# Relation stage of a graph stack: the row gather of each step issued ahead of the table look-ups

## The chip, the cores and the metric

The kernel runs on one core of a Trainium2 chip. The metric is the device time of one execution in microseconds (us). A core has five engines, each with an instruction queue of its own: TensorE (PE in the profile; PEld is its weight load), VectorE (DVE), ScalarE (ACT), GpSimd (POOL) and SyncE (SP, which here only starts transfers and waits for them). Sixteen DMA engines move data between memory and the core. POOL's transfers go out on DMA queue q0, SP's on q1.

## The reference

Four graph layers with residual connections on 1250 nodes of 768 features and 20000 edges. The second layer is a relational one with 34 edge types:

```
seg  = edge_type * n + dst
agg  = segment_sum(x[src], seg);  cnt = segment_sum(1, seg)
mean = agg / max(cnt, 1)                        # per relation and node
h1   = einsum('rni,rio->no', mean, W_rel) + x @ W_root + b_rgcn
xw   = h1 @ W_gcn;  out = segment_sum(xw[src] * norm, dst) + xw * dinv^2 + b_gcn
```

Each of the 34 relations has its own 768 x 768 matrix. All results are float32.

## The kernel before, in words

The layers run one after another on the core. This case is about the **relation stage**, which stands in the profile between about 565 and 1591 us.

For the relational layer the kernel lists, for every relation, the nodes that send an edge of it, packs them into chunks of 128 nodes (here 136 chunks, four to a relation), multiplies each chunk's rows by the relation's matrix, and stores the products in a table `messages` in memory. The next stage gathers from that table once for every edge, scaled by one over the count.

One chunk goes through the engines like this. POOL copies the chunk's node list into a column of `stage` (`place`, line 677) and gathers the 128 rows from `h_table` with an indirect DMA into one of four buffers of a ring (`gather`, line 681, RING = 4). DVE copies the landed rows into a fixed tile (`copy_rows`, line 1489), PE transposes them (line 1577), ACT and DVE split them into a high and a low part (lines 998 and 1493), PE multiplies (line 1586), ACT brings the product out (`rel_out`, line 992), and SP stores it to `messages` (`store`, lines 547 to 554) and waits until it has landed. Between the stores SP also loads the matrix of the relation after the next, in six pieces, waiting for earlier ones (`next_matrix`, lines 556 to 565). At the start of each relation ACT and DVE split the matrix just loaded (lines 987 and 1501).

The order is kept by counting semaphores. Those of this case:

- `R.addr`: POOL's `place` is done. `R.copied`: DVE's copies so far; step c of POOL waits until it is c before it gathers chunk c + 3, since that gather overwrites the buffer of chunk c - 1.
- `R.got[k]`: the gather into ring buffer k has landed. `R.ready`: POOL tells DVE that one more chunk may be copied; in step c it waits for the landing of chunk c + 2 and then raises it.
- `R.col_addr`, `R.col_got`, `R.col_kept`: keys copied, look-ups landed, results kept, of the look-ups described next.

In the same loop POOL also prepares the next stage. For every column of 128 edges it looks up two numbers per edge: the row of `messages` (from `slot_table`) and the weight (from `inv_table`). `look_up(m)` issues both as indirect DMAs of one number per partition (line 692). A round of four steps handles five columns: `take_keys` copies five columns of keys (line 687) and, after all ten look-ups have landed, `keep` writes the results back (line 697). Nothing in the relation stage reads those results; the sum stage behind it does.

After the loop a short loop handles the columns that are left (here one), and POOL raises `R.stored` when its part is done and all copies are made. SP and DVE wait for that before the sum stage. Then POOL waits for the last store and begins to gather from `messages` (line 786).

POOL executes its instructions in order: in each step, what stands behind a wait of POOL starts no earlier than the wait ends.

Of the kernel before, what the change touches and what calls it, by code (L numbers as in the profile page):

```python
# [173 lines left out]
def gnn_stack(nc, A, out):  # L174
# [25 lines left out]
    PER = RING + 1  # L200
# [15 lines left out]
    with ExitStack() as ctx:  # L216
# [3 lines left out]
        def sem(name):  # L220
            return ctx.enter_context(nc.semaphore(name))
# [144 lines left out]
        turn_taken = sem("turn_taken")  # L366
# [11 lines left out]
        R = RelSems(sem)  # L378
# [60 lines left out]
        def _(sp):  # L439
# [33 lines left out]
            def residual_tiles(n):  # L473
# [6 lines left out]
                def one(t, u, more, _):  # L480
                    xtile = x_place(n, u)
                    if more or n in S:
                        sp.wait_ge(g.xout, 16 * t)
                        if n != "L3":
                            sp.wait_ge(g.norm, t)
                    if n in S:
                        sp.dma_start(xtile, x_state[ds(t * P, P), :]).then_inc(g.xin, 16)
                    elif more:
                        sp.dma_start(x_place(n, 1 - u), x_state[ds(t * P + P, P), :]).then_inc(x_land[1 - u], 16)
                    sp.wait_ge(g.xadd, t + 1)  # L490
                    if n != "L3":
                        sp.dma_start(x_state[ds(t * P, P), :], xtile).then_inc(g.xout, 16)
                    elif more:
                        sp.dma_start(out[ds(t * P, P), :], xtile).then_inc(g.xout, 16)
                    else:
                        sp.dma_start(out[t * P:N, :], xtile[0:LASTROWS, :]).then_inc(g.xout, 16)
                    if n == "L0b":

                        sp.wait_ge(g.table, 16 * t)
                        sp.wait_ge(g.act, t + 1)  # L500
                        sp.dma_start(h_table[ds(t * P, P), :], tile_rows(h_act, t)).then_inc(g.table, 16)
# [116 lines left out]
        def _(pool):  # L618
# [55 lines left out]
            def place(c, k):  # L674

                at = pool.value_load(chunk_pos[0:1, ds(c, 1)], min_val=0, max_val=NT * NR - 1)
                pool.tensor_copy(stage[:, k:k + 1], node_list[:, ds(at, 1)]).then_inc(R.addr, 1)

            def gather(k):

                pool.indirect_dma_start(out=x_ring[:, k, :], out_offset=None, in_=h_table,  # L681
                                        in_offset=bass.IndirectOffsetOnAxis(stage[:, k:k + 1], 0)).then_inc(R.got[k], 16)
# [3 lines left out]
            def take_keys(j, n):  # L686
                pool.tensor_copy(key_at[:, :, 0:n], keys[:, :, ds(j, n)]).then_inc(R.col_addr, 1)

            def look_up(m):

                for a, tab in enumerate((slot_table, inv_table.bitcast(I32))):
                    pool.indirect_dma_start(out=found[:, a, m:m + 1], out_offset=None, in_=tab,  # L692
                                            in_offset=bass.IndirectOffsetOnAxis(key_at[:, a, m:m + 1], 0))\
                        .then_inc(R.col_got, 16)

            def keep(j, n):
                pool.tensor_copy(keys[:, :, ds(j, n)], found[:, :, 0:n]).then_inc(R.col_kept, 1)
# [16 lines left out]
            with pool.Fori(0, fours) as i:  # L714
                for k in range(RING):
                    c = RING * i + k
                    ahead, near = (k + RING - 1) % RING, (k + RING - 2) % RING
                    place(c + (RING - 1), ahead)
                    if k == 0:
                        pool.wait_ge(R.col_addr, i + 1)  # L720
                        pool.sem_inc(turn_taken, 1)
                    for m in ((0,), (1,), (2,), (3, 4))[k]:
                        if m > 0:
                            pool.wait_ge(R.col_got, 32 * PER * i + 32 * m)
                            pool.sem_inc(turn_taken, 1)
                        look_up(m)

                    pool.wait_ge(R.addr, c + RING)
                    pool.sem_inc(turn_taken, 1)
                    pool.wait_ge(R.copied, c)  # L730
                    pool.sem_inc(turn_taken, 1)
                    gather(ahead)

                    pool.wait_ge(R.got[near], 16 * i + (16 if k < 2 else 32))
                    pool.sem_inc(R.ready, 1)
                    if k == RING - 1:
                        pool.wait_ge(R.col_got, 32 * PER * i + 32 * PER)
                        pool.sem_inc(turn_taken, 1)
                        keep(PER * i, PER)
                        take_keys(PER * i + PER, PER)  # L740
# [50 lines left out]
        def _(act):  # L791
# [17 lines left out]
            def transform(n):  # L809
                s = T[n]  # L810
                turn_high(s, s.first, False)

                def one(t, u, more, _):
                    if more:
                        turn_high(s, t + (s.first + 1), True)
                    act.wait_ge(s.mm, KG * t + KG * (s.first + 1))
                    act.activation(halves(tile_rows(xw[:, 0, :, 0:D], t)), acc_out(u), ACT.Copy,
                                   scale=dinv[:, ds(t, 1)] if n not in S else 1.0).then_inc(s.ohigh, 1)
                    if n in S:

                        act.wait_ge(S[n].kept, t + 1)
                        act.wait_ge(S[n].best, 2 * t)
                        for k in range(2):
                            act.activation(pen[:, k, :], adj[:, ds(t, 1), k * (NP // 2):(k + 1) * (NP // 2)]
                                           .rearrange("p a n -> p (a n)"), ACT.Relu,
                                           bias=consts[:, 1:2], scale=-FAR).then_inc(S[n].pen, 1)
                tile_pairs(act, one)
# [18 lines left out]
            def agg_gcn(n, following=None):  # L846
                g = G[n]

                def high(t, busy):
                    counts_high(g, t, busy)  # L850
                if n != "L0a":
                    high(0, False)
                    if following:
                        split_high(w_no[following], 0, T[n].mm, KG * T[n].last)

                def one(t, u, more, _):
                    if more:
                        high(t + 1, True)
                    if n == "L0a" and isinstance(t, int) and t == 0:
                        split_high(w_no[following], 0, T[n].mm, KG * T[n].last)  # L860
                    if n != "L3":
                        root_and_relu(g, t, n in RESID)
                if n == "L0a":
                    for t in range(NT):
                        one(t, t % 2, t < NT - 1, True)
                else:
                    tile_pairs(act, one)
# [959 lines left out]
```

## Time and profile before

| what | value |
|---|---|
| three runs | 2691.71 us median, 2673.84 to 2701.95 |
| the profiled execution's own time | 2691.74 us |
| its span in the profile | 2689.9 us |
| mean granted TensorE clock | 0.96 |
| PE busy over the span | 2339.3 us (87%) |
| POOL busy over the span | 954.8 us (35%) |
| relation stage | about 565 to 1591 us, 1026 us |

The shares over the whole span mix stages with different limits. The relation stage has to be read by itself: which engine is busy in it, what each engine's idle time waits for, and the chain of work that ends it last. A line of the chain names what the next piece of work was released by; "SPq" is SP's own queue.

### The profile page before, as it was taken

To read this page: it belongs to the slowest core of one execution; us is meant where nothing else is said; L and a number is where in the kernel's file an instruction comes from. 1 tells how busy PE (TensorE), PEld (TensorE's weight loads), DVE (VectorE), ACT (ScalarE), POOL (GpSimd) and SP (SyncE) were. 2 spreads that over 40 slices of the span, in tenths; PEclk is the share of its full clock that TensorE was granted. 3 is DMA by queue.
4 is the path that set the end of the run, shared out by engine and by line. 5 is a ranking of instruction groups with operands and counts; after the bars stand their busy time and mean duration, and the time that the engine had idled before them with its cause. 6 is when DMAs were issued, how large, how long until landed. Compare 5 with 4: busy or idle time off the path is not lost.

```text
span 2689.9 us, 50504 instructions
## 1 busy us (share of the span) xinstructions
PE 2339.3 (87%) x13014; PEld 2175.2 (81%) x13015; DVE 1508.6 (56%) x2625; ACT 1068.5 (40%) x1833; POOL 954.8 (35%) x1138
## 2 busy tenths in 40 slices
PE   3777889879999999999999986778798979978899
PEld 1455789879999999999999974667698879978899
DVE  6655578644433443344334437777546776677534
ACT  3212422324333433343334435555332355356421
POOL 4766100025555555555555547776200000000000
PEclk9999999989999999999999998999899989989899
DMA  6000115355555555555555557777502010011102
GB/s 218 8 0 0 49 51 198 132 182 182 182 199 182 181 175 182 197 183 176 188 192 181 175 180 238 233 236 221 173 12 94 24 41 0 12 59 59 47 12 104
DMA packets 121823, 347.21 MB, mean 129 GB/s; under 512 B 30391, under 2 KB 31371, under 8 KB 121717
## 3 DMA queue, kind: packets, MB, share of 16 engines
q1 hardware_dynamic: 79973, 219.37, 23.4%
q0 software_dynamic: 41808, 127.32, 16.0%
q8 instruction: 22, 0.36, 0.1%
q14 instruction: 20, 0.16, 0.0%
HBM read 258.18 MB, written 92.26 MB: 130 GB/s over the span
## 4 chain that ended last, share of the span: by engine, by line
PE 38%; DMA 21%; issue 17%; DVE 11%; SPq 6%; ACT 3%; DVEq 2%; POOL 1%; POOLq 0%; ACTq 0%
PE ps L1586 17%; PE ps L1655 13%; DMA messages<-land 11%; DMA land<-in_L_gnn_W_rel 7%; PE ps L1721 4%; SPq L550 2%; DMA land<-messages,stage 2%; PE ps L1577 2%; PE ps L1795 2%; DVE xw L1544 1%; SPq L564 1%; DVE h_act L1155 1%; POOL land L786 1%; DVE land L1168 1%; SPq L573 1%
## 5 line engine op out<-in xcount | busy, mean ns | idle before, releaser
L1586 PE MATMUL ps<-w_a,h_t 128*128 128x384 f32 x4968 | 923.8, 342 | 11.0 <-issue 4.7
L1586 PEld LDWEIGHTS ps<-w_a,h_t 128*128 128x128 f32 x4968 | 874.9, 192 | 22.0 <-issue 14.1
L1493 DVE TENSOR_TENSOR h_t<-ps,h_t 128x256 fp32r<-128x256 f32 x408 | 172.3, 422 | 584.3 <-ACT h_t L998 448.0
L1655 PE MATMUL ps<-xw,agg_w 128*128 128x384 f32 x2500 | 462.1, 345 | 40.6 <-DVE agg_w L1177 29.8
L1655 PEld LDWEIGHTS ps<-xw,agg_w 128*128 128x128 f32 x2500 | 448.8, 193 | 50.3 <-issue 43.8
L1586 PE MATMUL ps<-xw,h_t 128*128 128x384 f32 x2448 | 457.5, 344 | 1.4 <-DVE h_t L1493 1.2
L1586 PEld LDWEIGHTS ps<-xw,h_t 128*128 128x128 f32 x2448 | 432.9, 190 | 4.1 <-issue 4.1
L998 ACT ACTIVATE h_t<-ps 128x256 fp32r<-128x256 f32 x408 | 156.8, 384 | 537.4 <-PE ps L1586 361.3
L692 POOL DMA_INDIRECT stage<-slot_table,stage x171 | 180.3, 1055 | 208.8 <-DMA stage<-inv_table,stage 155.1
L1577 PE MATMUL ps<-ident,land 128*128 128x128 f32 x1176 | 168.3, 281 | 87.7 <-DVE land L1079 35.7
L786 POOL DMA_INDIRECT land<-messages,stage x184 | 216.9, 1179 | 76.7 <-issue 44.6
L1795 PE MATMUL ps<-xw,agg_w 128*128 x736 | 181.1, 381 | 69.3 <-DVE xw L1544 48.3
L1577 PEld LDWEIGHTS ps<-ident,land 128*128 128x128 f32 x1176 | 142.4, 144 | 105.1 <-DVE h_t L1493 43.7
L1034 ACT ACTIVATE xw<-land,table x184 | 170.3, 936 | 143.5 <-SPq L588 80.4
L1795 PEld LDWEIGHTS ps<-xw,agg_w 128*128 128x128 f32 x736 | 133.7, 205 | 113.9 <-issue 113.5
L681 POOL DMA_INDIRECT h_act<-h_table,stage x139 | 141.7, 1019 | 231.7 <-DVE land L1489 100.0
L1544 DVE SCALAR_TENSOR_TENSOR xw<-land,table,xw x184 | 186.7, 1015 | 44.6 <-ACT xw L1034 27.9
L692 POOL DMA_INDIRECT stage<-inv_table,stage x171 | 177.9, 1040 | 58.8 <-issue 58.8
L657 POOL DMA_INDIRECT marks<-ones,stage x157 | 162.7, 1037 | 76.2 <-issue 47.6
L806 ACT ACTIVATE h_t<-ps 128x256 fp32r<-128x256 f32 x153 | 58.7, 385 | 244.2 <-PE ps L1586 171.4
L1721 PE MATMUL ps<-land 128*128 128x512 bf16 x552 | 116.9, 363 | 42.4 <-DVE land L1337 34.5
L992 ACT ACTIVATE land<-ps x136 | 110.8, 815 | 71.2 <-SPq L553 35.2
(226 smaller groups left out, 2191.3 us busy)
## 6 DMA issues: line engine op xcount, KB each, us to landing
land<-in_L_gnn_W_rel SPq DMA_DIRECT2D x198, 384.0 KB
messages<-land SPq DMA_DIRECT2D x136, 384.0 KB
land<-x_state SPq DMA_DIRECT2D x40, 384.0 KB, 3.1
messages<-land SPq DMA_DIRECT2D x9, 1536.0 KB, 17.0
land<-in_L_gnn_W SPq DMA_DIRECT2D x10, 1152.0 KB
x_state<-land SPq DMA_DIRECT2D x30, 384.0 KB, 2.3
adj<-x_state SPq DMA_DIRECT2D x10, 384.0 KB
h_act<-x_state SPq DMA_DIRECT2D x1, 3840.0 KB
```

Of the source, the lines that this page charges most:

```text
L657: pool.indirect_dma_start(out=marks[k], out_offset=bass.IndirectOffsetOnAxis(stage[:, 4 * u + k:4 * u + k + 1], 0), in_=ones[:, 0:1], in_o ...
L692: pool.indirect_dma_start(out=found[:, a, m:m + 1], out_offset=None, in_=tab, in_offset=bass.IndirectOffsetOnAxis(key_at[:, a, m:m + 1], 0))\
L786: pool.indirect_dma_start(out=y_ring[:, b, :], out_offset=None, in_=messages, in_offset=bass.IndirectOffsetOnAxis(stage[:, b:b + 1], 0)).t ...
L998: act.activation(h_t[:, 0, 2 * g:2 * g + 2, :], turn_group(g).rearrange("p (k n) -> p k n", k=2), ACT.Copy)\
L1034: act.activation(part(0, q, k), landed(q, k), ACT.Copy, scale=edge_weight[:, ds(j, 1)]).then_inc(Q.yhigh, 1)
L1493: dve.tensor_tensor(h_t[:, 1, 2 * g:2 * g + 2, :], turn_group(g).rearrange("p (k n) -> p k n", k=2), h_t[:, 0, 2 * g:2 * g + 2, :].bitcast ...
L1544: dve.scalar_tensor_tensor(part(1, q, k), landed(q, k), edge_weight[:, ds(j, 1)], part(0, q, k).bitcast(F32), ALU.mult, ALU.subtract).then ...
L1577: ins = pe.transpose(turn_out(k), tile[:, k * P:(k + 1) * P], ident[:])
L1586: ins = pe.matmul(acc(h), h_t[:, a, k, :], w[:, b, k, h * HF:(h + 1) * HF], start=(k == 0 and a == 0 and b == 0), stop=(stop and k == KB - ...
L1655: ins = pe.matmul(ps[:, 2 + 2 * u + h, 0:wide], at, xw[:, c, b, h * HF:h * HF + wide], start=first, stop=last, skip_group_check=True)
L1721: ins = pe.matmul(ps_flat[:, lo:hi], oh[:, k, 0:P], oh[:, k, P + lo:P + hi], start=False, stop=True, skip_group_check=True)
L1795: ins = pe.matmul(rel_acc(t)(h), agg_w[:, 0, k, :], part(b, q, k)[:, h * HF:(h + 1) * HF], start=False, stop=True, skip_group_check=True)
```

## The change

In each step of POOL's loop the row gather, its two waits and the `ready` signal now stand in front of the look-ups. The look-ups of a round are spread over its four steps as two columns, one, two and none, instead of one, one, one and two; and there are two waits on landed look-ups within a round where there were four (the fifth, ahead of `keep`, stays). The numbers of look-ups, gathers and copies are the same.

```
-                    if k == 0:
-                        pool.wait_ge(R.col_addr, i + 1)
-                        pool.sem_inc(turn_taken, 1)
-                    for m in ((0,), (1,), (2,), (3, 4))[k]:
-                        if m > 0:
-                            pool.wait_ge(R.col_got, 32 * PER * i + 32 * m)
-                            pool.sem_inc(turn_taken, 1)
-                        look_up(m)
-
                     pool.wait_ge(R.addr, c + RING)
                     pool.sem_inc(turn_taken, 1)
                     pool.wait_ge(R.copied, c)
                     pool.sem_inc(turn_taken, 1)
                     gather(ahead)

                     pool.wait_ge(R.got[near], 16 * i + (16 if k < 2 else 32))
                     pool.sem_inc(R.ready, 1)
+                    if k == 0:
+                        pool.wait_ge(R.col_addr, i + 1)
+                        pool.sem_inc(turn_taken, 1)
+                    if k == 1:
+                        pool.wait_ge(R.col_got, 32 * PER * i + 64)
+                        pool.sem_inc(turn_taken, 1)
+                    if k == 2:
+                        pool.wait_ge(R.col_got, 32 * PER * i + 96)
+                        pool.sem_inc(turn_taken, 1)
+                    for m in ((0, 1), (2,), (3, 4), ())[k]:
+                        look_up(m)
                     if k == RING - 1:
                         pool.wait_ge(R.col_got, 32 * PER * i + 32 * PER)
                         pool.sem_inc(turn_taken, 1)
```

## Rows read from the trace of the kernel before

**Rows 1.** Relation stage: length; PE, PEld, DVE, ACT, POOL busy us; clock; DMA share; GB/s.
```profile
565.00:1591.00 1026.00, 976.32 (x5718) 957.65 (x5718) 420.07 (x753) 410.33 (x751) 543.65 (x687) 0.98 0.57 183
```

**Rows 2.** The chain that ended last, relation stage alone, by line.
```profile
by line: DMA messages<-land 27.8%; issue 26.8%; DMA land<-in_L_gnn_W_rel 19.3%; PE ps L1586 7.5%; SPq L550 5.5%; SPq L564 2.8%; SPq L573 1.5%; SPq L400 1.4%; SPq L569 1.3%; SPq L399 1.2%; PE ps L1577 0.9%; DMA land<-in_L_gnn_W_root 0.9%; DM
```

**Rows 3.** What SP's queue waited for in the stage: us in total, times, longest.
```profile
SPq L553 <- DMA messages<-land: 276.4, 90, 6.2
SPq L562 <- DMA land<-in_L_gnn_W_rel: 139.1, 90, 3.2
```

**Rows 4.** Groups by line, relation stage: count | busy, mean ns | idle before, releasers.
```profile
L692 POOL DMA_INDIRECT stage<-slot_table,stage x171 | 180.3, 1055 | 208.8 <-DMA stage<-inv_table,stage 155.1 <-issue 52.8 <-POOL stage L687 0.8
L692 POOL DMA_INDIRECT stage<-inv_table,stage x171 | 177.9, 1040 | 58.8 <-issue 58.8
...
L681 POOL DMA_INDIRECT h_act<-h_table,stage x139 | 141.7, 1019 | 231.7 <-DVE land L1489 100.0 <-DMA h_table<-h_act 80.7 <-issue 31.9
...
L1489 DVE COPY land<-h_act 128x768 f32 (+1 forms) x137 | 78.7, 574 | 0.0
```

**Rows 5.** What PE waited for around the stage: us in total, times, longest.
```profile
PE ps L1577 <- DVE land L1489: 35.7, 25, 2.7
PE ps L1577 <- DVE land L1505: 14.5, 1, 14.5
```

**Rows 6.** The gathers of line 681, first until 860 us, then from 860 us.
```profile
L681 POOL DMA_INDIRECT h_act<-h_table,stage x43: 950/957/1717, 565.7 to 852.6; - x43
...
L681 POOL DMA_INDIRECT h_act<-h_table,stage x96: 948/954/1724, 860.8 to 1578.9; - x96
...
  DVE land L1489: 100.0, 39
```

**Rows 7.** Timeline of POOL and DVE, late part: start, us, engine, line, operation [idle before].
```profile
902.28 0.56 DVE L1489 COPY land<-h_act 128x768 f32 x1
903.69 0.95 POOL L681 DMA_INDIRECT h_act<-h_table,stage  x1 [3.20 <-DMA h_act<-h_table,stage]
...
910.14 1.23 POOL L692 DMA_INDIRECT stage<-slot_table,stage  x1 [2.68 <-DMA stage<-inv_table,stage]
910.71 0.55 DVE L1489 COPY land<-h_act 128x768 f32 x1
...
913.25 0.95 POOL L681 DMA_INDIRECT h_act<-h_table,stage  x1 [0.30 <-issue]
```

**Rows 8.** Timeline of POOL and DVE, early part, where gather and copy stand closest.
```profile
656.64 0.95 POOL L681 DMA_INDIRECT h_act<-h_table,stage  x1 [0.30 <-issue]
...
664.53 1.52 POOL L681 DMA_INDIRECT h_act<-h_table,stage  x1 [0.30 <-issue]
...
669.56 0.61 DVE L1489 COPY land<-h_act 128x768 f32 x1
```

**Rows 9.** The chain in order of time: the first gather and three stores (start, us).
```profile
565.65 4.89 DMA h_act<-h_table,stage
...
897.50 6.06 DMA messages<-land
...
904.98 4.01 DMA messages<-land
...
909.87 2.32 DMA messages<-land
```

**Rows 10.** Timeline of SP: where three of the matrix loads begin.
```profile
588.42 1.38 SPq L564 DMA_DIRECT2D land<-in_L_gnn_W_rel  x2
...
859.21 8.78 SPq L564 DMA_DIRECT2D land<-in_L_gnn_W_rel  x6
...
1484.27 10.28 SPq L564 DMA_DIRECT2D land<-in_L_gnn_W_rel  x6
```

**Rows 11.** Timeline at the stage's end: the last results kept, the next stage's first POOL row.
```profile
1589.68 0.19 POOL L697 COPY table<-stage 128x2 int32 x1 [2.44 <-DMA stage<-inv_table,stage]
...
1595.38 0.19 POOL L773 COPY stage<-table 128x4 int32 x1 [5.52 <-issue]
```

## The prediction

> **What bounds the kernel now.** The change touches one loop of POOL, so I read the relation stage by itself: first the busy times, then the chain that ended last, then the waits of SP, POOL and PE, and last the timeline of POOL against DVE's copies.
>
> The stage lasts 1026 us; PE is busy in 976.3 of them and POOL in 543.7 [rows 1]. All that a better order of other engines' work could give back is PE's idle time, 1026 - 976.3 = 49.7 us. POOL is about half busy.
>
> The chain runs mostly through DMA landings: the stores of `messages` hold 27.8% and the matrix loads 19.3% of the stage, with further shares of SP's own instructions; no POOL line is among the lines shown [rows 2]. SP waits 276.4 us for stores to land and 139.1 us for loads [rows 3]. SP's serial queue of stores and loads, hardly slower or faster than PE, sets the pace. A gather matters to the end only in two ways: if DVE has to wait for its rows, or if its packets slow a transfer that SP waits for.
>
> The first does not happen. DVE's 137 copies in the loop have 0.0 us of idle time before them [rows 4]. PE does wait 35.7 us for 25 of these copies [rows 5], but such a copy is late because DVE and ACT were busy or held up, not because rows were missing: its own idle entry is zero. On the other side POOL waits for the copies: 100.0 us [rows 4].
>
> That 100.0 us has two parts in time. Of the first 43 gathers none waits for a copy, of the 96 from 860 us on 39 do [rows 6]. POOL starts the stage behind and needs 290 us to draw level. From there a gather starts soon after the copy that frees its buffer: that copy ends at 902.28 + 0.56 = 902.84 and the gather starts at 903.69, 0.85 us later [rows 7]. Level or behind, rows are early: in the tightest place I found after the first copies, the gather at 656.64 belongs to the copy at 669.56, and the gather after it, behind which `ready` is sent, starts at 664.53 [rows 8]. The first gather of the stage landed 4.89 us after its start, with two others on the way [rows 9]; by that the rows of 656.64 were there at about 661.5, and DVE came 8 us later.
>
> **The change part by part.** The sum starts from the profiled execution, 2691.74 us (span 2689.9), which is within 0.1 us of the median, 2691.71.
>
> *What really moves.* POOL's order is a ring, so I write out both. Before, with L for a column's look-ups and G for a gather with its `ready`: L0 G0 L1 G1 L2 G2 L3 L4 G3 keep. After: G0 L0 L1 G1 L2 G2 L3 L4 G3 keep. In the sequence only L0 changes places with G0. Columns 1, 2, 3 and 4 stand just where they stood. The title of the change sounds larger than that.
>
> *Waits removed.* Column 1 no longer waits for column 0, nor column 4 for column 3, twice in each of 34 rounds. Column 4's wait is 2.68 us in the round shown [rows 7], so about 34 x 2.7 = 92 us of POOL's 155.1 us of waiting for look-ups [rows 4] go; column 1's wait had G0 before it and is worth little. All of it lies beside DVE's and PE's work: 0 us on the path.
>
> *The gather G3 earlier.* At 913.25 it starts 1.99 us after its copy ended (910.71 + 0.55), 1.14 us more than the 0.85 above [rows 7]. This lateness goes: 1.1 us a round, on a gather with several us in hand: 0 us. *G0 earlier*: the two look-up DMAs ahead of it take 1.055 + 1.040 us [rows 4] and two gaps of some 0.3; where POOL is behind, G0 starts 2.7 us earlier, where it is level it can only gain what it was behind its copy. On the path again 0 us.
>
> *The wait for `got` ahead of the look-ups, and `place` just ahead of its gather.* Before, L0's issue stood between G3 and the step that waits for G3's landing; now that wait can hold L0 back, at most the 4.89 us of a landing [rows 9] less what `keep` and G0 take. Queued behind it are L0, L1 and G1. POOL's budget: its work is 543.7 / 34 = 16 us a round; with the issue gaps (14 DMAs x 0.3 = 4.2 us) and all waits for look-ups left as they are (155.1 / 34 = 4.6 us) that is 24.8 us, and 29.8 us stand against it (below). So 0 us. If this cover were gone, POOL would fall behind by the difference in each round, and only after the several us in hand were spent would DVE wait.
>
> *Catching up.* POOL now saves 2.7 us a round and more, so it draws level within three or four rounds, not ten. Has lateness a price? Nine relations begin between 588.42 and 859.21, with POOL behind: 270.79 / 9 = 30.09 us each. Twenty-one begin from there to 1484.27, with POOL level: 625.06 / 21 = 29.76 [rows 10]. The difference, 0.33 us for each of about six relations that change over, is 2 us. I book -2 to -3 us, though it may be chance.
>
> *Contention of transfers, the unknown.* The trace doesn't show the new phases. A store took 2.32 us at 909.87, and 4.01 us at 904.98, 1.3 us behind the start of a gather [rows 7, 9]. So a meeting costs up to 1.7 us of SP's time. Bounds: each of 34 rounds has two gathers that move; if one of them in every round newly met a store it is +34 x 1.7 = +58 us, if one in every round stopped meeting one -58 us, cut to -50 by PE's idle time. I take 0, because the comparison of the two stretches is the nearest row: gathers that lay at quite another phase changed a relation by 0.33 us, 11 us over all 34.
>
> *The end and the start.* The last results are kept at 1589.68, and POOL's next row is at 1595.38, behind the last store's landing [rows 11]: more than 5 us of cover, and the last round's look-ups come no later than before. The start up to the first copies is untouched: 0 us.
>
> Sum: 2691.74 - 3 = **2689 us**.
>
> **The rivals.** *Slower by collisions.* With POOL level, a gather starts at a fixed 0.85 us after a copy, so if that phase is a bad one it is bad in every round. Place: SP's wait for a store. Price: 1.7 us a meeting. It decides from 27 / 1.7 = 16 new meetings on, one in every second round; at one a round the time is 2691 + 58 = 2750, at two rounds in three 2730. For it: DMA landings are most of the chain [rows 2]. Against it: two thirds of the stage run at that phase already, and not slower [rows 10]. The Trainium skill, "DMA: Bandwidth & Descriptors", section "Queues, rings and completion order", says that a DMA engine takes turns between the queues that have work for it, a packet at a time; by that rule an earlier gather on q0 takes turns from a store on q1, and this rival's time would come out if the moved gathers meet stores. The pair of stores above agrees with it.
>
> *Faster by fewer collisions.* The same price the other way: one meeting less in every second round gives -29 us, 2662; the floor is 2691 - 50 = 2641. For it: the early relations are the slower ones. Against it: the difference is only 0.33 us a relation.
>
> *Nothing reaches the transfers at all.* L0 is 256 single numbers a round and the gathers hardly move once POOL is level; then even the 3 us are missing: 2692, within my "same".
>
> **How the numbers follow.** This kernel's three runs span 2673.84 to 2701.95, so about 1% (27 us) is what a measurement can tell from no change. Forecast together with the last rival: 0.78. Faster: 0.13. Slower: 0.09. The forecast's own range is the spread of the runs, 2674 to 2704. For 8 in 10 it reaches down to the faster rival's 2662 and up to a third of the slower one's price (20 of 58 us, 2712).
>
> **What would show it.** After the change: POOL's 155.1 us of waiting for look-ups falls to 70 or less; more than 39 gathers wait for a copy, from well before 860 us; copies still have no idle time before them; PE busy time in the stage unchanged and the stage within 1000 to 1050 us. If copies show idle time, the claim that rows are early is wrong. If SP's 276.4 us of waiting for stores moves by more than 25 us and the stage with it, the contention term was the one that mattered, and the sign says which rival.

## The result and the profile after

The changed kernel takes 2708.49 us (median of 18 runs, 2690.85 to 2720.9) where the kernel before takes 2685.46 us (18 runs, 2660.77 to 2704.98). The ratio is 1.0088, interval [1.0062, 1.0113]: some 23 us **slower**, where I forecast a gain of 3. That lies inside the wide range I stated (2662 to 2712), above the narrow one (2674 to 2704), and on the other side of no change. It is less than the 27 us that I had called the limit of what a measurement can tell, but with 18 runs of each the interval leaves 1 out.

The profiled execution of the changed kernel (2691.57 us, span 2689.8) is one of its fastest and hides the loss. So I also read a second one of the same program on another chip (named *after_again* below, 2759.03 us, the slowest of its six there), and state from both what they share. First the relation stage of the first, columns as in [rows 1], then its chain by line as in [rows 2]:

```profile
565.00:1591.00 1026.00, 968.30 (x5725) 946.90 (x5725) 427.56 (x756) 414.67 (x754) 552.80 (x687) 0.99 0.56 184
```

```profile
by line: PE ps L1588 65.1%; issue 12.4%; PE ps L1579 8.6%; DMA land<-in_L_gnn_W_rel 2.3%; DVE land L1491 2.3%; DMA messages<-land 2.1%; ACT h_t L1000 1.5%; ACT w_a L989 0.9%; DVE w_a L1503 0.7%; DVE h_t L1495 0.6%; another core or an unknow
```

The chain that went through stores and matrix loads before [rows 2] now goes through PE's products. (Lines below POOL's block stand two lower than before: the copy is L1491, the transposes L1579, the products L1588, the high part L1000.) Next, what SP, POOL and PE waited for in that stretch (us in total, times, longest), and the copies' group:

```profile
SPq L553 <- DMA messages<-land: 215.1, 85, 6.3
...
POOL h_act L681 <- DVE land L1491: 226.0, 68, 6.3
...
POOL h_act L681 <- DMA stage<-inv_table,stage: 49.8, 27, 3.3
...
PE ps L1579 <- DVE land L1491: 45.6, 43, 2.1
...
L1491 DVE COPY land<-h_act 128x768 f32 (+1 forms) x137 | 77.6, 566 | 0.0
```

POOL's wait for look-ups ahead of another look-up, 155.1 us in [rows 4], is down to 6.0, and 49.8 us now end with a look-up ahead of a gather; its wait for DVE's copies is up from 100.0 [rows 4] to 226.0. SP waits 61 us less for stores than in [rows 3], yet the stage is no shorter. The copies still have no idle time before them, and still PE waits for more of them: 43 where [rows 5] had 25, 45.6 us in place of 35.7. The clock hides most of these 10 us: between 600 and 1540 us the granted clock was at the lower of its two levels, 1.2 GHz, for 27 us of the execution before and for 10 us of this one, in short stretches that came soon after PE had waited some 2 us. So PE is busy for 8.0 us less (968.3 for 976.3) with the same products. In the second execution the same rows, over its longer stage (586 to 1665 us), say it louder:

```profile
SPq L553 <- DMA messages<-land: 200.4, 83, 4.8
...
POOL h_act L681 <- DVE land L1491: 307.6, 87, 4.7
...
PE ps L1579 <- DVE land L1491: 79.6, 57, 2.2
```

What such a wait looks like, in the timeline of the second execution (start, us, engine, line, operation, idle before):

```profile
918.71 0.56 DVE L1491 COPY land<-h_act 128x768 f32 x1
...
920.12 0.97 POOL L681 DMA_INDIRECT h_act<-h_table,stage  x1 [4.64 <-DVE land L1491]
...
920.21 0.38 ACT L1000 ACTIVATE h_t<-ps 128x256 fp32r<-128x256 f32 x1 [1.10 <-PE ps L1579]
...
920.29 6.51 PE L1588 MATMUL ps<-w_a,h_t 128*128 128x384 f32 x36
...
921.39 0.95 POOL L692 DMA_INDIRECT stage<-slot_table,stage  x1 [0.30 <-issue]
...
922.67 0.39 ACT L1000 ACTIVATE h_t<-ps 128x256 fp32r<-128x256 f32 x1 [2.08 <-PE ps L1588]
...
925.16 0.95 POOL L692 DMA_INDIRECT stage<-inv_table,stage  x1 [0.30 <-issue]
...
927.35 0.38 ACT L1000 ACTIVATE h_t<-ps 128x256 fp32r<-128x256 f32 x1 [4.29 <-PE ps L1588]
...
928.16 0.56 DVE L1491 COPY land<-h_act 128x768 f32 x1
928.85 0.87 PE L1579 MATMUL ps<-ident,land 128*128 128x128 f32 x6 [2.04 <-DVE land L1491]
...
929.57 0.97 POOL L681 DMA_INDIRECT h_act<-h_table,stage  x1 [3.25 <-DVE land L1491]
```

The gather at 920.12 starts 0.85 us after the copy's end (918.71 + 0.56); four look-up DMAs follow without a break. PE's 36 products run from 920.29 in three groups of twelve, each of which raises PE's count and so frees a part of `h_t` that ACT fills again. ACT's second instruction follows 2.46 us after the first, the third only 4.68 us after that, though its wait, by the code, is for the second group, whose last product ends at 924.72 in the trace. DVE's low part and the copy follow ACT, PE runs dry for 2.04 us, and POOL, which waits for that copy, starts its next step 0.85 us behind it. I call an instruction of ACT's line L1000 that starts over 1 us after everything it waits for has ended a *late count*, and matched all 408 of the stage with what they wait for: 4 and 15 late ones in two executions before, 48 and 63 in two after. The ends of matmuls are modelled, so by them alone PE might have finished late. The trace's records of the count itself speak against that: the second group's count is recorded at 927.27, 2.55 us behind the modelled end, and the third group's at 927.40, only 0.13 us later, though the starts of that group's twelve products are spread over 1.9 us. PE had gone on, and the count arrived late. The next count is recorded less than 0.5 us behind for 27 of the 63 late counts of the second execution and for 14 of the 48 of the first, and for 0 and 3 in the two executions before.

### The profile page after: what moved, and what is told of

The parts are those of the page before. It is cut to its first block, busy times and chain, and to the rows that moved or that the text cites. A ratio compares the mean times of both kernels' runs of the same rounds, so it can differ in the third digit from the quotient of the medians.

```text
span 2689.8 us, 50368 instructions
## 1 busy us (share of the span) xinstructions
PE 2336.6 (87%) x13014; PEld 2176.0 (81%) x13015; DVE 1515.2 (56%) x2625; ACT 1070.3 (40%) x1833; POOL 968.6 (36%) x1138
## 4 chain that ended last, share of the span: by engine, by line
PE 64%; DVE 12%; issue 11%; DMA 5%; ACT 4%; DVEq 2%; POOL 1%; ACTq 0%; SPq 0%; POOLq 0%; another core or an unknown queue 0%
PE ps L1588 39%; PE ps L1657 13%; PE ps L1579 5%; PE ps L1723 4%; DMA land<-messages,stage 2%; PE ps L1797 2%; DVE xw L1546 1%; DMA land<-in_L_gnn_W_rel 1%; DVE h_act L1157 1%; DVE land L1491 1%; DMA messages<-land 1%; DVE land L1170 1%; POOL land L788 1%; ACT h_t L1000 1%; ACT land L878 1%
## 5 line engine op out<-in xcount | busy, mean ns | idle before, releaser
L1588 PE MATMUL ps<-w_a,h_t 128*128 128x384 f32 x4968 | 916.8, 341 | 10.5 <-issue 4.7
L1588 PEld LDWEIGHTS ps<-w_a,h_t 128*128 128x128 f32 x4968 | 868.5, 190 | 20.6 <-issue 13.1
L1657 PEld LDWEIGHTS ps<-xw,agg_w 128*128 128x128 f32 x2500 | 455.0, 195 | 49.5 <-issue 43.5
L1495 DVE TENSOR_TENSOR h_t<-ps,h_t 128x256 fp32r<-128x256 f32 x408 | 172.2, 423 | 554.9 <-ACT h_t L1000 364.5
L1588 PE MATMUL ps<-xw,h_t 128*128 128x384 f32 x2448 | 452.8, 341 | 0.3 <-issue 0.3
L1588 PEld LDWEIGHTS ps<-xw,h_t 128*128 128x128 f32 x2448 | 430.0, 188 | 0.6 <-issue 0.6
L1000 ACT ACTIVATE h_t<-ps 128x256 fp32r<-128x256 f32 x408 | 156.3, 384 | 587.6 <-PE ps L1588 388.9
L681 POOL DMA_INDIRECT h_act<-h_table,stage x139 | 152.3, 1096 | 402.1 <-DVE land L1491 226.0
L1579 PE MATMUL ps<-ident,land 128*128 128x128 f32 x1176 | 169.5, 282 | 96.8 <-DVE land L1491 45.6
L1579 PEld LDWEIGHTS ps<-ident,land 128*128 128x128 f32 x1176 | 140.9, 144 | 120.1 <-issue 56.6
L1797 PEld LDWEIGHTS ps<-xw,agg_w 128*128 128x128 f32 x736 | 139.4, 212 | 105.0 <-issue 104.8
L1723 PE MATMUL ps<-land 128*128 128x512 bf16 x552 | 115.6, 360 | 42.3 <-DVE land L1339 35.7
L1074 DVE TENSOR_TENSOR h_t<-ps,h_t 128x256 fp32r<-128x256 f32 x183 | 73.1, 420 | 116.6 <-ACT h_t L808 115.4
```

Source lines behind the costliest of these rows:

```text
L1000: act.activation(h_t[:, 0, 2 * g:2 * g + 2, :], turn_group(g).rearrange("p (k n) -> p k n", k=2), ACT.Copy)\
L1495: dve.tensor_tensor(h_t[:, 1, 2 * g:2 * g + 2, :], turn_group(g).rearrange("p (k n) -> p k n", k=2), h_t[:, 0, 2 * g:2 * g + 2, :].bitcast ...
L1579: ins = pe.transpose(turn_out(k), tile[:, k * P:(k + 1) * P], ident[:])
L1588: ins = pe.matmul(acc(h), h_t[:, a, k, :], w[:, b, k, h * HF:(h + 1) * HF], start=(k == 0 and a == 0 and b == 0), stop=(stop and k == KB - ...
L1657: ins = pe.matmul(ps[:, 2 + 2 * u + h, 0:wide], at, xw[:, c, b, h * HF:h * HF + wide], start=first, stop=last, skip_group_check=True)
L1723: ins = pe.matmul(ps_flat[:, lo:hi], oh[:, k, 0:P], oh[:, k, P + lo:P + hi], start=False, stop=True, skip_group_check=True)
```

## The experiments

All ratios are to the kernel before, timed on the same chip; the profile's rows are of one execution of each. The table sets each kernel beside three rows of its profile: POOL's wait for the copies and PE's wait for the copies (line pairs L681 <- copy and transposes <- copy, in the window 600 to 1560 us) and PE's busy time in the 940 us from 600 to 1540.

| kernel | ratio [interval] | POOL waits for copies, us / times | PE waits for copies, us | PE busy of 940 us |
|---|---|---|---|---|
| half_slow | 0.9856 [0.9818, 0.9894] | 11.2 / 8 | 8.1 | 930.4 |
| gap_short | 0.9883 [0.9846, 0.9921] | 29.3 / 11 | 12.1 | 923.8 |
| spread_again | 0.9903 [0.9867, 0.9939] | 8.6 / 8 | 20.3 | 917.7 |
| pause_behind | 0.9913 [0.9878, 0.9948] | 42.7 / 22 | 13.6 | 922.7 |
| gap_short_again | 0.9919 [0.9889, 0.9949] | 44.6 / 21 | 13.4 | 923.8 |
| spread | 0.996 [0.9931, 0.9988] | 12.1 / 12 | 28.5 | 907.8 |
| before_spread | 0.9997 [0.9969, 1.0024] | 257.7 / 94 | 35.8 | 898.4 |
| before, before_again | 1; 1.0006 [0.9971, 1.0041] | 100.0 / 39; 24.0 / 9 | 33.1; 25.6 | 901.5; 906.2 |
| half | 1.0013 [0.9984, 1.0043] | 439.0 / 101 | 32.1 | 903.2 |
| gap | 1.0053 [1.0025, 1.0081] | none: copies wait 60.1 us for POOL | 46.0 | 893.7 |
| waits_only | 1.0058 [1.0026, 1.009] | 253.7 / 95 | 46.2 | 891.2 |
| after | 1.0088 [1.0062, 1.0113] | 222.0 / 66 | 43.4 | 893.8 |
| step_later | 1.0126 [1.0081, 1.0171] | 242.9 / 78 | 64.5 | 874.0 |
| after_again | 1.0144 [1.01, 1.0187] | 287.1 / 81 | 75.6 | 863.8 |
| burst_ahead | 1.015 [1.0107, 1.0192] | 199.7 / 37 | 59.5 | 878.5 |
| pause_far | 1.0163 [1.0123, 1.0203] | 189.4 / 76 | 66.3 | 871.4 |
| order_only | 1.0183 [1.0151, 1.0216] | 0.9 / 1: copies wait 90.3 us for POOL | 75.5 | 865.6 |

The last two columns follow the time nearly down the whole table: what separates these kernels is mostly how long PE waits for a copy that is not made. The clock adds to it. Between 600 and 1540 us it was at its lower level, half the higher one, for 38 us in pause_far and 31 in after_again, against 3 in half_slow and pause_behind, nearly always soon after a wait of PE. Half of that is lost, so by estimate some 15 us of the widest gaps in the table are the clock's. Between half and half_slow (7 and 3 us) it hardly counts.

### The two halves of the change

order_only is the changed kernel in which each column's look-ups wait for the column before, as they did (the changed kernel's own two waits go); waits_only is the kernel before without the two waits:

```
 order_only:  for m in ((0, 1), (2,), (3, 4), ())[k]:
+                 if m > 0:
+                     pool.wait_ge(R.col_got, 32 * PER * i + 32 * m)
 waits_only:  for m in ((0,), (1,), (2,), (3, 4))[k]:
-                 if m > 0:
+                 if m in (2, 3):
                      pool.wait_ge(R.col_got, 32 * PER * i + 32 * m)
```

> The new order alone: gather and ready first, look-ups behind, spread as two columns, one, two, none, but every look-up still waits until the one before it has landed (four waits a round, as before). Theory A (what costs is that POOL is level with the copies, so each gather starts 0.85 us after a copy): column 4's wait is kept, so the last gather of a round stays late by 1 to 2 us and POOL catches up slowly; within 8 us of the kernel before. Theory B (what costs is the order, L0 and L1 in a row behind the first gather): slower by 15 to 25 us, the whole of the change's loss.

> The order of before (one column's look-ups ahead of each gather, two in the fourth step), but columns 1 and 4 no longer wait for the column before them. Theory A (POOL level with the copies): POOL saves 2.7 us a round, draws level within a few rounds, gathers start 0.85 us after their copies; slower by 15 to 25 us. Theory B (the order): within 5 us of the kernel before.

Two more runs repeated the two kernels unchanged:

> The changed kernel once more, for a second profiled execution and a second ratio. Both theories: about 1.009 of the kernel before (plus 17 to 29 us). If the profiled execution is a typical one (about 2708 us), its relation stage should be some 15 to 25 us longer than the 1026 us of before under A and B alike; if the stage is not longer, the time went elsewhere.

> The kernel before once more, for a second profiled execution. Both theories: ratio 1.000 within 0.003; relation stage 1010 to 1030 us, POOL level with the copies only from 800 us or later.

order_only gave 1.0183, 49 us, which neither A nor B had forecast, for a reason of its own, which its waits show (POOL's row, whole stage; then the copies' group, whose idle time is the last entry):

```profile
POOL stage L692 <- DMA stage<-inv_table,stage: 291.7, 115, 5.8
```

```profile
L1488 DVE COPY land<-h_act 128x768 f32 (+1 forms) x137 | 78.4, 572 | 99.2 <-POOLq L726 98.9
```

With the look-ups behind the gather and each waiting for the last, POOL spends 291.7 us in landings, falls behind, and the copies wait 98.9 us for it. So the new order needs the waits removed. Taking the waits away alone cost 0.6%, about 16 us, within what A had forecast, and brought POOL level (253.7 us of waiting for copies). On the same chip the changed kernel, after_again, gave 1.0144, more than A and B had forecast: the loss is real, and by these ratios the waits alone are less than half of it. before_again gave 1.0006. Its POOL is hardly ever level: 9 gathers wait for a copy, and copies wait 11.6 us for POOL.

### Runs of five transfers

In the changed kernel a gather and two columns stand in a row: five indirect DMAs. I called it P that such a run makes the count late. spread shares the ten look-ups out as 2, 3, 3, 2 behind the gathers; gap puts a pause of some 2 us (six waited-for memsets) inside each pair of columns; half leaves the look-ups of the weights out; burst_ahead keeps the pairs but puts them ahead of the gather.

```
 spread:       if k > 0:
                   pool.wait_ge(R.col_got, 32 * PER * i + (0, 32, 80, 128)[k])
               for m, which in (((0, (0, 1)),), ((1, (0, 1)), (2, (0,))),
                                ((2, (1,)), (3, (0, 1))), ((4, (0, 1)),))[k]:
                   look_up(m, which)
 gap:          for m in ((0, 1), (2,), (3, 4), ())[k]:
+                  if m in (1, 4):
+                      for j in range(6): pool.memset(...); pool.wait_ge(pre.pads, ...)
                   look_up(m)
 half:         look_up(m, (0,))          # its waits and keep cut to match
 burst_ahead:  kernel before, with ((0, 1), (2,), (3, 4), ())[k] and waits at k in (1, 2)
```

> The changed kernel with the ten single look-ups of a round spread as 2, 3, 3, 2 behind the four gathers, each step first waiting for the look-ups of the step before; never more than three look-ups in a row. Theory P (what costs is a run of a gather and four look-ups in a row: while it goes out, the count of finished products that PE raises reaches ACT 1.1 or 2.6 us late, up to twice a round, and PE then waits for the next copy): those late counts go; ratio to before 0.998 to 1.008, not more than the run with the two waits dropped (1.006). Theory L (what costs is that gathers start 0.85 us after their copies): they still do; 1.009 to 1.014 like the changed kernel.

> The changed kernel with about 2 us of small POOL memsets, each waited for, between the two columns of each pair; same order, same waits on look-ups, so a run is a gather and two look-ups, then two more after a pause. Theory P: late counts go or get rare, ratio 0.998 to 1.008. Theory L: gathers still level with the copies; 1.009 to 1.014.

> The changed kernel without the look-ups of the weights (inv_table), so half of the look-ups are left out and the weights of the next stage are not looked up: a pair of columns is two look-ups in a row, not four. Theory P: late counts go, ratio below 1.005. Theory L: gathers level as in the changed kernel, 1.009 to 1.014.

> The order of before (look-ups ahead of the gather of their step), but with the changed kernel's spread over the steps (two columns, one, two, none) and its waits: runs of four look-ups are back, ahead of a gather. Theory P: late counts as in the changed kernel or nearly, ratio 1.007 to 1.016. Theory L: as the run with the two waits dropped, 1.003 to 1.008.

spread beat both kernels (0.996), half came back to 1.0013, burst_ahead was as slow as the changed kernel, though there the gather stands last. Over-1-us late counts: burst_ahead 67, half 1, gap 1, but spread 44, so P held in three and not in the fourth: spread was fast with late counts, and faster than P's range. L, by which the gather's place behind the copy costs, missed in all four; half, whose gathers wait for copies most often (101 times), shows no loss against the kernel before. gap lost by making POOL too slow: its copies wait 60.1 us for POOL (table).

### A shorter pause, and the even share in the old order

gap_short is gap with two memsets in place of six, before_spread the kernel before with spread's share ahead of the gathers, spread_again a repeat.

```
 gap_short:     for j in range(2): pool.memset(...); pool.wait_ge(pre.pads, ...)
 before_spread: kernel before, look-ups ((0, 0'), (1, 1', 2), (2', 3, 3'), (4, 4'))[k]
```

> The changed kernel's order (gather first), with the single look-ups shared out two, three, three and two behind the four gathers, each step waiting for the look-ups of the step before: a second run of the same program, which was 0.996 [0.9931, 0.9988] of the kernel before. Theory P (runs of five indirect DMAs in a row on POOL make the product's count late, and the copy of the next chunk with it): faster than the kernel before again, 0.994 to 0.999, stage from the first copy to the first sum 1000 to 1015 us, PE's wait for the copy between 600 and 1560 us 20 to 35 us. Rival N (the gain was between executions, as the pre-stages differ by 16 us): 0.999 to 1.004.

> The kernel before's order (look-ups ahead of the gather) with the same even share of single look-ups, two, three, three and two, each step waiting for the look-ups of the step before; three waits in a round where the kernel before has four. Theory P (only how many indirect DMAs stand in a row counts, not whether the gather is first): like the even share behind the gathers, 0.993 to 1.000, PE's wait for the copy 20 to 35 us. Rival O (the gather first is worth something by itself, and the even share only keeps it): 1.000 to 1.006, no better than the kernel before, PE's wait for the copy 33 us or more. Rival L (landing waits: a look-up waits for one issued a step earlier and no longer for one issued just before, so POOL stays level): POOL level behind the copies and 0.99 to 0.997.

> The changed kernel with a pause of about 0.8 us (two waited-for memsets in place of six) between the columns of each pair of columns, so that runs of five indirect DMAs are broken into three and two; the longer pause (about 2 us) gave 1.0053 [1.0025, 1.0081], with one late count over 1 us in the stage and POOL 18 to 22 us behind the copies. Theory P: most late counts still go (fewer than 20 over 1 us, where the changed kernel has 48 and 63), POOL keeps nearer the copies, 0.997 to 1.004. Rival D (what breaks the run is the time, not that it is broken, and 0.8 us is too short): 40 late counts or more and 1.007 to 1.015 as the changed kernel. Rival B (POOL's own budget is what costs, as in the longer pause): DVE's copies wait for POOL 30 us or more, 1.004 to 1.010.

gap_short gave 0.9883, better than any theory allowed: with some 1.7 us of idling added to each round of POOL (two gaps of 1.16 us in place of 0.30), the kernel is 2% faster than the changed one and 1.2% faster than before (late counts: 1). spread_again gave 0.9903, also faster than P's range, and before_spread 0.9997 with PE waiting 35.8 us, next to what O said. Breaking the runs is thus not all: before_spread has no run of five and gains nothing. It differs from gap_short and spread in POOL's wait for copies: 257.7 us in 94 waits, against 29.3 in 11 and 12.1 in 12.

### Is it the break, or the pause?

pause_behind has the same two short pauses behind each pair of columns, meant to leave the runs whole.

```
 pause_behind: look_up(m)
+              if m in (1, 4):
+                  for j in range(2): pool.memset(...); pool.wait_ge(pre.pads, ...)
```

> The changed kernel with the same two short pauses as the kernel with the short pause (two waited-for memsets each), but behind each pair of columns, not inside it: POOL does the same work with the same waits, and the runs of five indirect DMAs stay whole. Theory P (an unbroken run of five makes the product's count late): as the changed kernel, 1.005 to 1.015, 40 late counts or more, PE's wait for the copy between 600 and 1560 us 40 us or more. Rival D (the pauses work by shifting POOL's steps or by slowing them, wherever they stand): as the short pause inside the runs, 0.985 to 0.995, PE's wait for the copy under 25 us.

> The changed kernel with the short pause inside each pair of columns once more (it gave 0.9883 [0.9846, 0.9921]). Theory P and rival D alike: 0.984 to 0.994, PE's wait for the copy under 25 us, fewer than 10 late counts. Rival N (its gain was that of a few executions or of one chip): 0.996 to 1.004.

P's forecast fell: with whole runs of four look-ups the pauses worked just as well, 0.9913 against 0.9919 on the same chip. Late counts were 22 and 3, PE's waits the same. But P's condition was not kept either. Only 23 runs of five stayed unbroken (under 0.5 us between their DMAs) where the changed kernel's two executions have 58 and 63, since the gather now often stands apart from its look-ups. So a pause need not stand inside the run, but whether an unbroken run of five costs by itself is not settled by this. A stretch of pause_behind shows what has changed (timeline, columns as above):

```profile
907.22 0.97 POOL L681 DMA_INDIRECT h_act<-h_table,stage  x1 [0.97 <-POOL stage L677]
...
909.18 0.95 POOL L692 DMA_INDIRECT stage<-slot_table,stage  x1 [0.99 <-issue]
...
910.65 0.56 DVE L1496 COPY land<-h_act 128x768 f32 x1
...
912.95 0.95 POOL L692 DMA_INDIRECT stage<-inv_table,stage  x1 [0.30 <-issue]
...
916.36 0.98 POOL L681 DMA_INDIRECT h_act<-h_table,stage  x1 [1.01 <-DMA stage<-inv_table,stage]
```

No gather here is released by a copy. The one at 907.22 follows POOL's own `place`, the four look-ups, 0.99 us behind their gather, stand around the copy at 910.65, and the next gather starts 5.15 us after that copy's end, not 0.85.

### Released by the copies, or going by its own chain

That gave theory S: the loss comes from POOL being released by the copies, chunk for chunk. step_later keeps the release and moves POOL one chunk back; pause_far puts the pauses into the steps without a run of five; half_slow slows POOL down in half, the kernel without long runs.

```
 step_later: -pool.wait_ge(R.copied, c)
             +pool.wait_ge(R.copied, c + 1)
 pause_far:  for m in ((0, 1), (2,), (3, 4), ())[k]:
                 look_up(m)
+            if k in (1, 3):
+                for j in range(2): pool.memset(...); pool.wait_ge(pre.pads, ...)
 half_slow:  half, with range(14) memsets ahead of m in (1, 4)
```

> The changed kernel, but each step of POOL waits for one copy more before it issues its gather (for the copy of the chunk whose number it has, where the changed kernel waits for the one before), so that POOL still goes at the copies' beat, but one chunk (some 7 us) further behind them; nothing else differs. Theory S (the loss comes from POOL being released by the copies chunk for chunk, so that its look-ups fall at the same place of every chunk; a POOL that goes by its own chain is free of it): slow as the changed kernel, 1.004 to 1.016, POOL's wait for the copy between 600 and 1560 us 150 us or more, PE's wait for the copy 40 us or more. Rival B (being some 4 to 8 us behind the copies is by itself the better place for the gathers and look-ups): 0.986 to 0.996, PE's wait for the copy under 25 us.

> The changed kernel with the two short pauses (two waited-for memsets each) in the steps that have no run of five: behind the look-ups of the second step and behind the gather of the fourth. POOL does the same work as in the two kernels with short pauses that gave 0.988 to 0.992. Theory S (pauses take POOL's slack, so that it is no longer released by the copies): 0.986 to 0.996, POOL's wait for the copy under 60 us, PE's wait for the copy under 25 us. Rival P2 (a pause helps only inside or right behind a run of five): 1.004 to 1.015, PE's wait 40 us or more.

> The changed kernel without the look-ups of the weights (the output lacks the weights), with two long pauses of 14 waited-for memsets a round, some 8 us, about what the ten look-ups left out and the two short pauses take. Without the pauses this kernel gave 1.0013 [0.9984, 1.0043], POOL waiting 439.0 us for the copies. Theory S: POOL's wait for the copies falls below 100 us and the time to 0.984 to 0.995, though POOL is only made slower. Rival R (only the number of look-ups in a row counts, and here there are three at most): 0.998 to 1.005, no change.

half_slow: 0.9856, the fastest of all, against 1.0013 without the memsets. POOL does more, the rest does the same, and PE's wait for copies falls from 32.1 us in half to 8.1 (half, then half_slow):

```profile
PE ps L1581 <- DVE land L1493: 32.1, 22, 2.6
```

```profile
PE ps L1586 <- DVE land L1498: 8.1, 10, 2.6
```

So POOL's timing costs something even without runs of five, and R's forecast of no change fell. The memsets also break half's runs of three (a gather and two look-ups), so the pair does not part the release from the runs altogether; but late counts, 1 and 0, can't be what the memsets removed. step_later: 1.0126, with POOL waiting 242.9 us for copies and PE 64.5, so POOL being one chunk behind does not help while it is still released by copies, at the same 0.85 us behind one (B is out). pause_far missed S's number: 1.0163. POOL's wait for copies, 189.4 us in 76 waits, says why. The pauses fell into steps that had time to spare, POOL stayed bound to the copies, and the time stayed with it. S's condition (waits under 60 us) was not met, so this run does not decide on S, and my forecast of which pause would free POOL fell.

**What is shown and what is not.** Two pairs differ only in idle work of POOL or its place: half and half_slow, and pause_far and pause_behind. In both the one whose POOL is seldom released by the copies is faster, by 1.6% and 2.5%, and keeps PE 27 and 51 us busier in the 940. The two kernels of a pair ran on different chips, each beside the kernel before. They show that POOL's timing costs, with the same or more work. The other end also costs: where POOL is so late that copies wait for it (gap, order_only) the time is lost again, and before_again, with 24.0 us of waiting for copies and no gain, lies on that side too. Theory S does not explain everything: spread's POOL is as free (12.1 us), and its two runs gave 0.996 with 44 late counts and 0.9903 with 15; half is released most often and only as fast as the kernel before.

That long runs add to the loss where POOL is released by the copies is supported, not isolated: with runs of five such kernels give 1.006 to 1.016, without (half, before_spread) 0.9997 to 1.0013. Where the late counts sit fits that: of after_again's 63, 55 have ACT starting behind the start of a run's fifth DMA. Sorted by the end of what ACT waits for, it is sharper: of the 58 waits that by the trace should have ended between the starts of the fourth and the fifth DMA of an unbroken run, 54 ended late, of the other 350 only 9 (in the first execution 38 of 55, and 10 of 353). When step_later moves POOL by a chunk, one of the two groups moves too: of after_again's 63, 30 are in the second and 30 in the fourth chunk of a relation; of step_later's 45, 30 are in the first, 8 in the fourth and 7 in the second.

Open is the last link: why PE's count reaches ACT late beside such a run, and what delays the copy in half, which has 1 late count and is still 1.6% slower than half_slow.

## Why the prediction was wrong, step by step

- **"SP's serial queue ... sets the pace"** failed. SP's wait for stores fell from 276.4 us [rows 3] to 215.1 and 200.4 with the stage no shorter, and the chain went over to PE. The fast kernels keep PE busy for 918 to 930 of 940 us while SP still waits 193 to 272 us for stores. The chain of [rows 2] was that of one execution in which two near-equal paths ran side by side: in before_again, the same program, PE's products hold 43.6% of the chain and the stores 2.6%. The bound I took from PE's idle time (49.7 us to win) was the right reading: the fastest kernel here, half_slow, gained 1.4%, some 39 us.
- **Copies never wait for rows** held (0.0 us). **"A gather matters to the end only in two ways"** did not follow. There is a third: the time at which POOL's transfers fall, set by what releases it. The row was in my own text, PE's 35.7 us for 25 copies [rows 5]; I explained it by "DVE and ACT were busy or held up" and did not ask by what.
- **Waits removed** held in what goes: 155.1 us [rows 4] fell to 6.0, below the 70 I had named. **"0 us on the path"** is the term that failed. Taken away by themselves the waits cost 0.6%, about 16 us (waits_only), and two short pauses put back into the changed kernel take off more than its loss. Without the waits POOL's idle time moved to its wait for copies (100.0 to 226.0), which holds POOL's transfers to one place behind each copy.
- **Catching up, -3 us**: POOL did draw level early. Until 860 us the changed kernel's gathers wait for a copy 12 times, where [rows 6] had none. But being level brought no gain: kernels with a level POOL took 1.000 to 1.016, so the sign was wrong. The comparison of [rows 10], 30.09 against 29.76 us, set a POOL that was late beside one that was mostly level, and lacked the third state, POOL free and not late, that later runs brought.
- **Contention**: my slower rival had the sign and the condition ("a gather starts at a fixed 0.85 us after a copy, so if that phase is a bad one it is bad in every round") and the wrong place and price: SP's wait for stores did not grow, it fell by 61 and 76 us. By the rule cited there from the Trainium skill ("DMA: Bandwidth & Descriptors", "Queues, rings and completion order") the moved gathers would take turns from the stores; SP's falling waits give no sign of it.
- **`got` wait and `place`, 0 us**: held; no copy waited for POOL in the changed kernel, so its budget (24.8 us against 29.8) was enough. **Start and end, 0 us**: nothing in the rows speaks against it. **"PE busy time in the stage unchanged"** did not hold to the microsecond: it fell by 8.0 us with the clock.
- **The chances**: 0.09 for slower rested on the row-10 comparison and on the view that POOL's time off the path is free. Both are the same error. That 2708 still lies inside the wide range is luck: the kernel before itself measured 2685.46, 6 us under the base of my sum, and 23 us is just under the bound of 27 that I took from three runs.

## What to carry to other kernels

An engine off the critical path can still cost time by *when* it works: look at what releases it before and after the change, and if a removed wait turns into a wait for the bound engine's chain, price that as a risk, not as zero. Try the change with the helper engine slightly slower as well: here two idle stretches of about 1 us a round turned a loss of 0.9% into a gain of about 1%. Check the granted clock before two executions are called equal. Where two paths are nearly equal, read the bound engine's busy time and its small waits in the stage; the chain of one execution names only the path that came last that time.

## What the hardware showed beyond expectation

- An instruction of ACT that waits for PE's products started 2.6 us behind their modelled end, right after four look-up DMAs of POOL in a row (0.95 us each with 0.30 us between them), and the count it waits for is recorded as late, 0.13 us ahead of the next one; late counts of over 1 us were 45 to 67 in the five executions with runs of five where a gather waits for the copy and the ratio is above 1.008, 44 in spread, and 22 or fewer in the others.
- POOL's own pace is fine-grained: a waited-for memset costs it 0.26 us, and two of them between look-ups stretch the gap of 0.30 us to 1.16.
- Two executions of the changed program differed by 67 us (2691.57 and 2759.03), on different chips, the relation stage by some 46 of them. One profile is not the median.
